# Two tiles of each quad summed by an accumulating transfer instead of GpSimd additions

### What is the reference?

```python
x = jnp.swapaxes(top_feat.reshape(b * n, t, c), 1, 2)
y = lax.conv_general_dilated(x, conv_w, window_strides=(1,), padding='VALID', dimension_numbers=('NCH', 'OIH', 'NCH'), feature_group_count=c)
y = y + conv_b[None, :, None]
y = jnp.swapaxes(y, 1, 2)
mu = jnp.mean(y, axis=-1, keepdims=True)
var = jnp.mean(jnp.square(y - mu), axis=-1, keepdims=True)
ln = (y - mu) * lax.rsqrt(var + LN_EPS) * ln_gamma + ln_beta
act = jnp.where(ln >= 0, ln, NEG_SLOPE * ln)
out = jnp.mean(act, axis=1)
...
x = x + _L1_conv_ref(_gn(x), ...)
```

### What was edited?

For each quad of a step, the two GpSimd additions become one transfer issued from GpSimd's queue. It reads `bent[:, g]` (128 x 1024 float32, 512 KB) and adds it to the two neighbouring rows of `total`. The counter `pool_added` becomes one semaphore for each quad, raised by 16 per transfer; the transfer waits for the one of the step before, and so does the activation that writes `bent` again. The rest of GpSimd's work keeps its order.

```diff
@@ -1182,7 +1182,6 @@
     LIFT_AT = {(0, 0): 1, (0, 3): 2, (0, 2): 3, (0, 1): 4, (1, 2): 5, (1, 1): 6, (1, 3): 7, (1, 0): 8}
     BENT_AT = {(0, 0): 1, (0, 3): 2, (0, 1): 3, (0, 2): 4, (1, 2): 5, (1, 1): 6, (1, 0): 7, (1, 3): 8}
     DVE_AT = {(0, 0): 1, (0, 3): 2, (1, 0): 3, (1, 3): 4}
-    POOL_AT = {(0, 1): 1, (0, 2): 2, (1, 2): 3, (1, 1): 4}
     with ExitStack() as ctx:
         def sb(name, shape, dt=F32):
             return ctx.enter_context(nc.sbuf_tensor("p4_" + name, shape, dt))
@@ -1259,12 +1258,16 @@
         lifted = sem("lifted")
         bent_done = sem("bent_done")
         dve_added = sem("dve_added")
-        pool_added = sem("pool_added")
+        summed = [sem("summed0"), sem("summed1")]
         mid_loaded = sem("mid_loaded")
         gained = sem("gained")
         finished = sem("finished")
         stored = sem("stored")
         block = ctx.enter_context(nc.Block())
+
+        def sums_until(v):
+
+            return 16 * (v - v // TO)
 
         def adds_until(v):
 
@@ -1344,18 +1347,20 @@
                 pool.tensor_tensor(g_l[rows, k, c, :], full[rows, k, c, :], g_h[rows, k, c, :].bitcast(F32),
                                    ALU.subtract).then_inc(low_done, 1)
 
-            def add(v, g, j):
+            def add(v, g):
+
                 if v % TO == 0:
                     return
-                row = total[:, v // TO % 2, g * BANKS + j, :]
-                pool.wait_ge(bent_done, NT * v + BENT_AT[g, j])
-                if v % TO > 1:
-                    pool.wait_ge(pool_added, adds_until(v - 1) - 4 + POOL_AT[g, j])
-                pool.tensor_tensor(row, row, bent[:, g, j - 1, :], ALU.add).then_inc(pool_added, 1)
+                at = g * BANKS + BY_POOL[0]
+                pool.wait_ge(bent_done, NT * v + max(BENT_AT[g, j] for j in BY_POOL))
+                if sums_until(v - 1) > 0:
+                    pool.wait_ge(summed[g], sums_until(v - 1))
+                pool.dma_start(total[:, v // TO % 2, at:at + 2, :], bent[:, g], accum_op=ALU.add
+                               ).then_inc(summed[g], 16)
 
             def finish(b, t):
                 pool.wait_ge(dve_added, adds_until(b * TO + TO - 1))
-                pool.wait_ge(pool_added, adds_until(b * TO + TO - 1))
+                pool.wait_ge(summed[t // BANKS], sums_until(b * TO + TO - 1))
                 if NT * b + t > 1:
                     pool.wait_ge(finished, NT * b + t - 1)
                 pool.tensor_tensor(scaled[:, t % 2, :], total[:, b % 2, t, :], gain[:], ALU.mult).then_inc(gained, 1)
@@ -1367,14 +1372,12 @@
                 for c in range(2):
                     low(w, w, c)
             for v in range(STEPS):
-                add(v, 0, 1)
+                add(v, 0)
                 if v + 2 < STEPS:
                     low(v + 2, v % 2, 0)
-                add(v, 0, 2)
-                add(v, 1, 2)
+                add(v, 1)
                 if v + 2 < STEPS:
                     low(v + 2, v % 2, 1)
-                add(v, 1, 1)
                 if v >= TO and 2 <= v % TO < 6:
                     for t in (2 * (v % TO) - 4, 2 * (v % TO) - 3):
                         finish(v // TO - 1, t)
@@ -1415,8 +1418,8 @@
                     to = bank[:, g, j, :]
                 else:
                     to = bent[:, g, j - 1, :]
-                    if adds_until(v - 1) > 0:
-                        act.wait_ge(pool_added, adds_until(v - 1) - 4 + POOL_AT[g, j])
+                    if sums_until(v - 1) > 0:
+                        act.wait_ge(summed[g], sums_until(v - 1))
                 act.activation(to, bank[:, g, j, :], ACT.Prelu, scale=rstd[:, g, j:j + 1], alpha=LEAK
                                ).then_inc(bent_done, 1)
 
@@ -1576,7 +1579,8 @@
             inverse(STEPS - 1, 1)
             for j in BY_DVE:
                 add(STEPS - 1, 1, j)
-            dve.wait_ge(pool_added, 4 * (TO - 1) * B)
+            for g in range(2):
+                dve.wait_ge(summed[g], sums_until(STEPS - 1))
             for t in range(NT):
                 dve.wait_ge(dve_added, 4 * (TO - 1) * B)
                 dve.tensor_tensor(total[:, 1, t, :], total[:, 1, t, :], gain[:], ALU.mult).then_inc(gained, 1)
```

### What did one profiled run look like?

The page is one execution under the profiler, slowest core; times in us unless marked ns, Lnnn a source line. Parts: engine busy times, 40 slices in busy tenths (PEclk is TensorE's granted clock), DMA queues, the critical chain, the costliest instruction groups (busy, mean ns, idle before and its releaser), DMA issues. The chain is left out here.

```text
span 5534.1 us, 75548 instructions
## 1 busy us (share of the span) xinstructions
PE 4918.6 (89%) x23936; PEld 3698.1 (67%) x23936; DVE 4475.2 (81%) x7803; ACT 3606.5 (65%) x7666; POOL 2436.8 (44%) x1540
## 2 busy tenths in 40 slices
PE   7999899999999996767777779898989989998987
PEld 6888788888888884555555545555555555555655
DVE  4333588888888885677767789999999999999998
ACT  3333577777777773333222258888888888788877
POOL 1000000000000002343344358888888888879897
PEclk9999999999999998888888889999999999999999
DMA  5665433333333332233222234444444444444443
GB/s 188 208 213 196 129 91 92 92 92 91 88 89 86 90 92 93 95 105 104 91 91 91 91 122 135 139 142 139 145 143 139 146 136 150 132 145 136 147 133 121
DMA packets 471612, 684.72 MB, mean 124 GB/s; under 512 B 99889, under 2 KB 230961, under 8 KB 471218
## 3 DMA queue, kind: packets, MB, share of 16 engines
q1 hardware_dynamic: 471218, 679.89, 39.5%
HBM read 478.43 MB, written 201.33 MB: 123 GB/s over the span
## 5 line engine op out<-in xcount | busy, mean ns | idle before, releaser
L1616 PE MATMUL p_bank<-p_g_h,p_win 128*128 128x512 f32 (+1 forms) x3328 | 1453.9, 437 | 152.3 <-POOL p_g_l L1344 77.7
L1616 PE MATMUL p_bank<-p_g_l,p_win 128*128 128x512 f32 (+1 forms) x3328 | 1347.3, 405 | 0.0
L1354 POOL TENSOR_TENSOR p_total<-p_total,p_bent 128x512 f32<-128x512 f32 x800 | 1127.8, 1420 | 246.5 <-ACT p_bent L1420 246.5
L1616 PEld LDWEIGHTS p_bank<-p_g_h,p_win 128*128 128x128 f32 (+1 forms) x3328 | 649.3, 195 | 520.8 <-issue 263.1
L605 DVE TENSOR_REDUCE p_nmax<-p_score 128x1 f32<-128x1024 f32 x512 | 627.2, 1225 | 165.8 <-PE p_score L484 165.7
L572 ACT ACTIVATE p_e_h<-p_turned 128x512 fp32r<-128x512 f32 x1024 | 556.7, 597 | 290.2 <-PE p_turned L496 290.0
L1344 POOL TENSOR_TENSOR p_g_l<-p_full,p_g_h 128x512 fp32r<-128x512 f32 (+1 forms) x416 | 688.1, 1654 | 102.0 <-ACT p_g_h L1387 87.6
L1616 PEld LDWEIGHTS p_bank<-p_g_l,p_win 128*128 128x128 f32 (+1 forms) x3328 | 653.7, 196 | 106.8
L855 POOL MEMSET p_ident<- 128x128 f32 x1 | 0.2, 205 | 1525.6 <-POOLq L362 1525.6
L612 DVE TENSOR_TENSOR p_e_l<-p_turned,p_e_h 128x512 fp32r<-128x512 f32 x1024 | 656.0, 682 | 11.1 <-ACT p_e_h L572 2.1
L562 ACT ACTIVATE p_expd<-p_score,p_nmax 128x1024 f32<-128x1024 f32 x512 | 574.3, 1122 | 11.0 <-DVE p_nmax L605 11.0
(11 more groups left out here) (196 smaller groups left out, 8501.8 us busy)
## 6 DMA issues: line engine op xcount, KB each, us to landing
p_win<-chosen SPq DMA_DIRECT2D x416, 256.0 KB, 2.8
p_win<-chosen SPq DMA_DIRECT2D x416, 192.0 KB, 3.1
p_f_win<-feat_rows SPq DMA_DIRECT2D x208, 256.0 KB, 3.7
p_f_win<-feat_rows SPq DMA_DIRECT2D x208, 192.0 KB, 4.1
p_x_tok<-in_x SPq DMA_DIRECT2D x16, 2048.0 KB, 10.8
qk_hi<-p_qk_out SPq DMA_DIRECT2D x64, 512.0 KB, 2.7
qk_lo<-p_qk_out SPq DMA_DIRECT2D x64, 512.0 KB, 3.6
v_split<-p_v_out SPq DMA_DIRECT2D x64, 512.0 KB, 3.2
```

The lines of the kernel that those rows point to most:

```text
L1354: pool.tensor_tensor(row, row, bent[:, g, j - 1, :], ALU.add).then_inc(pool_added, 1)
L1616: ins = pe.matmul(bank[:, g, j, :], win[rows, v % 2, c, t * P:(t + 1) * P], gg[rows, v % 2, c, :], start=c == 0 and part == 0, stop=c == 1 ...
```

### What were the times without the change?

| what | value |
| --- | --- |
| median of 3 runs | 5533.29 us (5523.43 to 5538.05) |
| profiled execution | 5535.87 us, span 5534.1 us |
| TensorE matmul busy | 4918.6 us (89%) |
| VectorE busy | 4475.2 us (81%) |
| ScalarE busy | 3606.5 us (65%) |
| GpSimd busy | 2436.8 us (44%) |
| DMA | 684.72 MB, mean 124 GB/s |

### What did the forecast say?

VectorE was taken as nearest to a limit, about 6% idle, capping the gain at about 135 us. Removing TensorE's waits in finishing steps, with transfers assumed to fit, gave 5533 - 73 = 5460 us, between 5400 and 5600.

### Did it help?

The kernel now needs 3.0% more time.

The kernel after takes 5695.34 us (median of 4 runs, 5692.27 to 5705.7), the kernel before 5534.68 us beside it. The ratio is 1.0297 with a 95% interval of 1.0277 to 1.0317: 161 us slower.

The account below looks back on a forecast made before the run.

Parts of the forecast that it names:

- GpSimd holds TensorE back in the steps that finish an image: Convolution phase, four of 26 steps: GpSimd has 15.1 us of work in 10.4, TensorE waits 77.7 us; gain 65 to 80.
- In ordinary steps nothing that matters waits for GpSimd: Convolution phase, ordinary steps of some 10.4 us: nothing that matters waits for the additions; ScalarE never waits for a bent buffer.
- The tap product collides mainly with the low parts, which stay: VectorE's tap product, 1,751 ns with GpSimd beside it, 986 otherwise: only a little more gain, since the low parts stay.
- The issue of two transfers fits beside 9.4 us of other GpSimd work: Image-finishing steps: without the additions GpSimd needs 9.4 us plus the issue of two transfers, which was said to fit.
- The transfers fit the DMA engines: Two 512 KB transfers per step add 0.3 to 0.6 to DMA engines 0.43 to 0.45 busy; some 9 us each.
- The way to the other side: Slow accumulation saturates the DMA engines; each step waits for sums and loads, 0.8 us a step: 5,626 us; slower, chance 0.26.

### Why was the prediction wrong?

The forecast was 5,460 us, between 5,400 and 5,600, faster with a chance of 0.62. The time was 5,695.

Two terms first. In each step VectorE multiplies a window of features by the seven taps (the tap product), and GpSimd makes the low part of the features; each does so in two pieces, of 128 and of 96 rows, and both read SBUF.

**The main cause** is a race between two engines that the issue of the first transfer tipped. The issue takes 0.88 us of GpSimd, waits for both of its tiles where the addition had waited for one (it starts 1.96 us into the step instead of 0.81), and stands ahead of the 128-row low part. That part ends 0.22 us later, VectorE's 128-row tap product ends 0.23 us later, and VectorE's 96-row tap product arrives 0.06 us behind GpSimd's 96-row low part instead of ahead of it. It then stands for the whole low part: 1.77 us instead of 1.01. Together that is 0.23 + 0.76 = 0.99 us; the ordinary step went from 10.41 to 11.39. Shown by order alone: with transfers of 32 KB, issued first, the kernel took 5657.3 us; issued after the 128-row low part, with the same issues and bytes, 5488.5 us. With the full transfers the same swap gives 5574.7 for 5695.3, and the kernel as changed with one wait more, the 96-row low part behind the 96-row tap product, 5565.3.

The sum of the measured parts, against a kernel before at 5,536: additions taken out, 5,480 (-56); both issues (of 32 KB transfers), behind the 128-row low part, 5,488.5 (+8.5, little more than the noise); the first issue ahead of the low part, 5,657 (+169); the full bytes, 5,695 (+38).

- *GpSimd holds TensorE back in the steps that finish an image; that is worth 65 to 80 us.* Right in kind, a little large: 56 us with the additions simply left out, and TensorE's wait for the low parts gone. The five long steps of an image fell from 68.3 us together to 61.0, not to the 52 of five ordinary ones. Tap products are still held there (one lasted 3.02 us), as the finishing tiles keep GpSimd's own work; that this is the whole rest was not tested. In the kernel as changed they took 63.3 us: some 35 us of the forecast gain came, and was lost several times over elsewhere.
- *In ordinary steps nothing that matters waits for GpSimd, so they keep 10.4 us.* This is the step that failed. In 1,800 us of the kernel as changed, the trace has no idle time of VectorE before the 96-row tap product, and a mean of 1,639 ns for it instead of 986: the wait shows as a longer instruction. The prediction read only the waits on semaphores. The trace of before had the sign of it, means of 1,751 and 986 ns for tap products of like size, while the shortest of either size took 0.67 to 0.68 us there. With the 96-row low part made to wait for the 96-row tap product, the latter's mean was 681 ns (162 of them).
- *The tap product collides mainly with the low parts, which stay.* Before, that holds for the 128-row product; the 96-row one waited for the rest of an addition and then held up the low part. The low parts stayed, but not their order with the tap products. The prediction took the collision as a fixed cost which could only shrink. Who pays depends on tenths of a microsecond: the 96-row tap product started 0.16 to 0.43 us ahead of the low part (medians) in the kernels with a step of 10.4 us and no added wait, and 0.06 to 0.07 us behind it where the step was 11.4.
- *The issue of two transfers fits beside 9.4 us of other GpSimd work.* The prediction gave it no time. At 0.88 us each, two make the finishing steps' sum 11.2 us, more than 10.4. This cost little: with the issues behind the 128-row low part the five long steps took 61.7 us together, against 61.0 without transfers, and the kernel 8.5 us more. By their place in the queue the issues cost 169 us more, mostly in the ordinary steps, where GpSimd has time to spare. A sum of busy time can't tell this.
- *The transfers fit the DMA engines: 0.3 to 0.6 more of them, and some 9 us before a buffer is wanted.* The share rose by 0.44 to 0.45, within the estimate, and the landing took 6.9 us in the median, below 9. But at 0.9 busy it took up to 12.0 us, and the features' loads came up to 4.3 us late. The bytes cost 38 us in the kernel as changed and 86 us when the ordinary step was short again, 79 of these in the two steps of each image that follow the issue of a 2 MB transfer. So even without the collision the change did not pay: 5,575 us. The prediction's sum had this term at zero.
- *The way to the other side: the DMA engines saturate, 5,626 us.* The time was nearer than the forecast, the mechanism was not the main one: with a sixteenth of the bytes the kernel still took 5,657 us.

On the landing, the Trainium skill, page "DMA: Bandwidth & Descriptors", section "Anatomy of one DMA — SWDGE (gpsimd) path", gives a fit of 2.0 us + bytes / 436e3. For 512 KB that is an estimate of 3.2 us. Here an accumulating transfer of this size took at least 4.5 us and 6.9 in the median, beside other loads, and one of 32 KB 3.4; the measurement decides.

The same page of the Trainium skill, section "SWDGE vs HWDGE vs iDMA", states that accumulating needs GpSimd's path. Here it was issued from GpSimd only, and another queue was not tried.

### What carries over to other kernels?

Where VectorE and GpSimd both work in SBUF at the same time, compare each instruction's duration with its shortest one in the trace: the excess is a wait that no list of waits shows, and who pays depends on who starts first. Before taking work off GpSimd, or putting an issue into its queue, read from the timeline which instructions start within some tenths of a microsecond of each other, and ask who will be first afterwards; then place the issue behind the work that others meet, or order the two by a semaphore (one wait gave back 130 us here; whether it would make the kernel before faster was not tried). A transfer that adds in SBUF isn't free work: two of 512 KB per 11 us took the DMA engines to 0.9 busy, and their bytes cost 38 to 86 us, where taking 5.7 us of additions per step off GpSimd had been worth 56 us.

### What did the runs show of the hardware?

- The VectorE operation with two SBUF inputs (`p_tapped`, 512 elements in each of 96 partitions) took 0.68 us alone and 1.77 us when it started 0.06 us after a GpSimd operation of 1.28 us: it ended 0.55 us after that one did. When VectorE came 0.17 to 0.24 us earlier than GpSimd, it took 0.68 and GpSimd's operation 1.60 to 1.66. That the blocking goes either way by so small a difference, and comes out the same in 164 of 208 steps, was not expected.
- The issue of a transfer on GpSimd took 0.87 to 0.88 us in the median, with 4 KB or 256 B in each of 128 partitions.
- Accumulating in SBUF takes more of the DMA engines per byte than the other transfers: 19.7% of 16 x 5,704 us for 209.74 MB is 86 us of one engine per MB; 39.0% for 679.89 MB is 52. Those transfers differ in more than the addition (they go to or from HBM, mostly in smaller packets), and an accumulating one was not compared with a plain copy in SBUF, so how much the addition itself costs stays open.
